# Global attention from a combined query-key weight, with its biases folded in, and the first own tile's layers begun inside it

## The chip, the cores and the metric

The kernel runs on all 8 cores of one Trainium2 chip (two dies, cores 0 to 3 and 4 to 7). Every core runs the same program on its own share of the tokens, with no exchange between cores. All arithmetic is float32. The metric is the device time in microseconds (us) of the slowest core. A core has five engines that run their own instruction streams and meet at semaphores: PE (TensorE, matmul), DVE (VectorE), ACT (ScalarE), POOL (GpSimd) and SP (SyncE, here only DMA issues).

## The reference

For one sequence `x` of T = 2048 tokens with 128 channels:

```
mod = silu(c) @ wmod                  # six vectors of 128: sa, ca, ga, sb, cb, gb
h = layernorm(x) * (1 + ca) + sa
q, k, v = h @ Wq + bq, h @ Wk + bk, h @ Wv + bv        # one head of width 128
scores = q @ k.T / sqrt(128), causal mask
m = max over ALL scores;  e = exp(scores - m);  w = e / (sum over ALL of e)
x = x + ga * (w @ v)                  # ga, gb: pushed to at least 0.25 in size
h = layernorm(x) * (1 + cb) + sb
for 6 layers:                         # 16 heads of 64, windows of 32, look-back one window
    h = local_attention(shift(h)) + h;  h = gated_ffn(shift(h)) + h
out = x + gb * h
```

The softmax of the first attention has one maximum and one sum for the whole 2048 x 2048 matrix, so every core needs all scores once for the sum, and then the scores of its own queries again for its own outputs. The layers that follow look back only 32 tokens (and shift by one), so a core computes its own tokens and some of those ahead of them.

## The kernel before, in words

A core's stream is OWN = 512 tokens in four tiles of 128, of which the last USED = 451 are needed. The arena is one large SBUF buffer that the phases share; `ps` is PSUM, eight banks of 512 columns.

**Preparation.** SP loads the own tokens (`own_x`), then all 2048 tokens in four pieces, then the weights `wq`, `wk`, `wv` and the biases, masks and tables; ACT's queue loads `c`, the identity and `wmod`. DVE computes LayerNorm statistics of 20 tiles (4 own, 16 of the sequence): `statistics` (L944), `deviations` (L951 and a chain of nine small operations, L954 and L931 to L938) and `normalised` (L959) into `xntok`. PE transposes the tiles (L370, `normed`), ACT applies `1 + ca` and `sa` while it copies them to `hT` (`modulated`, L700). PE then projects by channel: five query and four key products of 512 columns (`by_channel`, L409), each of which ACT copies out with its bias (L706), and the values by token (`by_token`, L414), to which DVE adds the bias (L999). This lasts until the first score chunk at L447.

**The sum over all scores.** CHUNKS is 24 pieces of up to 1024 queries for one tile of 128 keys. They go key tile by key tile: for key tiles 0 to 7 one chunk of 1024 and one of 1024 down to 128; for key tiles 8 to 15 one chunk each, of 1024 down to 128. For each, PE makes the scores in one of three pairs of banks (L447), DVE adds the diagonal mask (L1009, where there is a diagonal), reduces to a maximum by partition (L1010) and negates it (L1011), and ACT takes the exponential with its sum (L734). PE may begin chunk i when ACT has done chunk i - 3.

**Own attention.** For each key tile s: `own_scores` (PE, 451 columns, L458), mask (DVE, L1023), exponential (ACT, L742) and the product with the values (PE, L476), which accumulates in bank 7 over 16 key tiles. Six banks hold scores, so PE runs four key tiles ahead. The global maximum goes over PE twice (L370 and L468), the sum once (L481).

**From the attention to the layers.** DVE adds the attention to `x1` (L1035), PE transposes all four tiles, DVE normalises tile 0 (`normalised_stream(1, ...)`), PE transposes it back, ACT writes `xa` (`before_layers`, L746) and the shifted input `xs` (L758, L759). Then come the layers' iterations, a hand-written order over 20 (layer, tile) elements on every engine: element e's projections (L495), norms (L1069 to L1130), scores (L551), values (L576), head maps and the FFN, with element n + 1's projections inside the iteration of element n. POOL does rotations, norms and softmax subtractions of these (L1277 to L1311). Tiles 1 to 3 are normalised by DVE inside the first iteration (`normalised_stream(2, ...)`), and element 1 needs them: its projection waits for `xa` of tiles 1 to 3.

## Time and profile before

| what | us |
|---|---|
| median of 3 runs | 513.89 (513.26 to 516.62) |
| the profiled execution, its own time | 516.47 |
| its span, slowest core (core 3) | 514.7 |
| spans of the eight cores | 511.1 to 514.7 |
| PE busy in the span | 448.8 (87%) |
| DVE, ACT, POOL busy in the span | 381.5, 385.4, 236.8 |
| first score chunk to the end of the sum (L447 to the last L1011) | 30.9 to 70.4 |
| own attention, to the update of x1 | 69.6 to 95.8 |
| first projection of the layers, first of element 1 | 100.9, 124.1 |

Times within the execution are counted from the first instruction of the span. The span is 1.8 us shorter than the execution's own time, since what lies before the first and after the last instruction is not in it. A float32 matmul appears as two records in the trace, a transpose as one. Waits of an engine stand in brackets behind the instruction that waited, with the releaser.

### The profile page before, as it was taken

The numbers are of one execution on the slowest core, as the hardware profiler recorded it, in microseconds if no ns is written. First come the engines' busy times: TensorE is split into PE (matmuls) and PEld (weight loads), VectorE is DVE, ScalarE is ACT, GpSimd is POOL, SyncE is SP. The second block draws the span as 40 slices with busy tenths as digits, with TensorE's granted clock in tenths as the row PEclk, the third lists the DMA queues.
The fourth block names the chain that finished last, engine by engine and source line by source line (L and its number), as shares of the span: only waits on it lengthen the run. The fifth ranks groups of instructions, "written<-read, shape, count | busy, mean of one in ns | idle before, by whom it ended". The sixth has DMA issues, their size and how long they took to land.

```text
span 514.7 us, 10963 instructions; the slowest of 8 cores (511.1 to 514.7 us)
## 1 busy us (share of the span) xinstructions
PE 448.8 (87%) x3620; PEld 307.8 (60%) x3620; DVE 381.5 (74%) x943; ACT 385.4 (75%) x762; POOL 236.8 (46%) x223
## 2 busy tenths in 40 slices
PE   3899989637799989779999999999999999998874
PEld 3354435215476766546667667677676776776763
DVE  5657774385798866688888789789888889879622
ACT  1635564134589988758999989999998999998874
POOL 2000000034765644386576576566565666646500
PEclk9988999776899999889999999999999999999995
DMA  7666000000000000600000600051002300000000
GB/s 171 169 213 201 1 1 1 0 0 0 1 6 8 2 2 2 204 10 3 2 2 8 202 10 1 2 181 37 3 1 84 123 1 1 3 1 1 3 1 15
DMA packets 21283, 21.57 MB, mean 42 GB/s; under 512 B 7278, under 2 KB 19180, under 8 KB 20332
## 3 DMA queue, kind: packets, MB, share of 16 engines
q1 hardware_dynamic: 20796, 20.41, 13.1%
q10 hardware_dynamic: 432, 0.46, 0.5%
q8 instruction: 30, 0.49, 0.4%
q14 instruction: 25, 0.20, 0.1%
HBM read 20.67 MB, written 0.20 MB: 41 GB/s over the span
## 4 chain that ended last, share of the span: by engine, by line
PE 60%; DVE 24%; issue 9%; ACT 3%; POOL 2%; DMA 1%; DVEq 1%; SPq 0%; ACTq 0%; POOLq 0%
PE ps L370 11%; PE ps L495 9%; PE ps L624 6%; PE ps L447 6%; PE ps L551 5%; PE ps L576 5%; PE ps L603 4%; PE ps L592 4%; DVE small L1094 4%; PE ps L644 3%; PE ps L458 2%; PE ps L476 2%; DVE small L1155 2%; DVE arena L1183 2%; DVE small L1087 1%
## 5 line engine op out<-in xcount | busy, mean ns | idle before, releaser
L370 PE MATMUL ps<-ident,arena 128*128 128x128 f32 x568 | 96.9, 295 | 38.9 <-DVE arena L1183 15.5
L370 PEld LDWEIGHTS ps<-ident,arena 128*128 128x128 f32 x568 | 68.1, 148 | 73.6 <-DVE arena L1183 23.4
L495 PE MATMUL ps<-wqkvb,arena 128*128 128x512 f32 x156 | 81.8, 628 | 6.3 <-issue 4.4
L1305 POOL TENSOR_TENSOR arena<-arena,small 128x512 f32<-128x512 f32 (+1 forms) x38 | 37.2, 978 | 75.9 <-DVE small L1147 75.9
L1298 POOL TENSOR_TENSOR arena<-arena,small 128x512 f32<-128x512 f32 x38 | 48.6, 1296 | 46.5 <-DVE small L1112 46.5
L1277 POOL TENSOR_TENSOR arena<-tabb,scl 128x256 f32<-128x256 f32 x20 | 14.8, 738 | 95.2 <-PE ps L370 95.2
L1285 POOL TENSOR_TENSOR arena<-arena 128x512 f32<-128x512 f32 x38 | 47.8, 1279 | 19.9 <-DVE arena L1070 19.9
L1291 POOL TENSOR_TENSOR arena<-arena 128x512 f32<-128x512 f32 x40 | 50.8, 1269 | 8.3 <-DVE arena L1080 8.3
L576 PE MATMUL ps<-arena 64*128 64x256 f32 x304 | 47.9, 441 | 2.6 <-ACT arena L817 2.3
L551 PEld LDWEIGHTS ps<-KT,QTz 128*64 128x64 f32 x1120 | 37.2, 142 | 20.5 <-ACT QTz L804 14.0
L804 ACT ACTIVATE QTz<-ps 64x512 f32<-64x512 f32 (+1 forms) x76 | 42.4, 558 | 4.9 <-PE ps L370 3.9
L551 PE MATMUL ps<-KT,QTz 128*64 128x64 f32 x1120 | 42.3, 229 | 3.6 <-ACT KT L792 2.6
L823 ACT ACTIVATE arena<-ps 128x1024 f32<-128x1024 f32 x38 | 38.7, 1019 | 2.6 <-PE ps L576 2.0
L592 PEld LDWEIGHTS ps<-arena,wqkvb 128*64 128x64 f32 x608 | 32.8, 137 | 13.0 <-issue 12.9
L1311 POOL TENSOR_TENSOR arena<-arena,small 128x512 f32<-128x512 f32 (+1 forms) x38 | 37.2, 979 | 6.3 <-DVE small L1156 6.2
L603 PE MATMUL ps<-arena,wob 128*128 128x128 f32 x304 | 39.3, 283 | 0.0
L447 PE MATMUL ps<-arena 128*128 128x512 f32 (+3 forms) x80 | 36.5, 607 | 1.8 <-ACT ps L734 1.8
L495 PEld LDWEIGHTS ps<-wqkvb,arena 128*128 128x128 f32 x156 | 25.8, 196 | 19.9 <-issue 16.9
L603 PEld LDWEIGHTS ps<-arena,wob 128*128 128x128 f32 x304 | 35.6, 192 | 3.3 <-ACT arena L829 3.3
L592 PE MATMUL ps<-arena,wqkvb 128*64 128x128 f32 x608 | 37.4, 276 | 0.0
L576 PEld LDWEIGHTS ps<-arena 64*128 64x128 f32 x304 | 29.7, 209 | 12.3 <-ACT arena L817 6.8
L624 PE MATMUL ps<-arena,w1b 128*128 128x128 f32 (+1 forms) x228 | 35.6, 298 | 1.3 <-ACT arena L845 1.3
(131 smaller groups left out, 889.8 us busy)
## 6 DMA issues: line engine op xcount, KB each, us to landing
wqkvb<-in_L_ffn_Wqkv SPq DMA_DIRECT2D x6, 1536.0 KB, 8.7
wob<-in_L_ffn_Wo SPq DMA_DIRECT2D x6, 512.0 KB, 8.6
w1b<-in_L_ffn_W SPq DMA_DIRECT2D x6, 341.0 KB, 3.3
arena<-const_own_mask SPq DMA_DIRECT2D x1, 1216.0 KB, 9.0
arena<-in_L_attn_x SPq DMA_DIRECT2D x4, 256.0 KB, 7.8
w2b<-in_L_ffn_W SPq DMA_DIRECT2D x12, 64.0 KB
tabb<-const_rotary SPq DMA_DIRECT2D x1, 512.0 KB, 9.3
arena<-in_L_wmod ACTq DMA_DIRECT2D x1, 384.0 KB, 7.2
```

Source lines behind the costliest of these rows:

```text
L370: return nc.tensor.transpose(o, i, ident[0:n, 0:n])
L447: last = mm(ps[:, o + c0:o + c0 + w], kT0[:, P * s:P * s + P], qT0[:, OWN + q0 + c0:OWN + q0 + c0 + w], start=True, stop=True)
L495: return mm(o, xs[e % 2][:, W:], wqkvb[:, w:w + 512], start=True, stop=True)
L551: last = mm(sc[h][64 * (w % 2):64 * (w % 2) + 64, o:o + 64], Qz[:, p, w, :], K3[:, p, W * w:W * w + NK], start=True, stop=True)
L576: last = mm(yp[h][:, o:o + 256].rearrange("p (a m) -> p a m", a=PR // 2), xw[e % 2][rows, P * par:P * par + P], half_of(pT, e, h)[rows, :] ...
L592: last = mm(o.rearrange("p (w q) -> p w q", w=4), wqkvb[:, w:w + DH], y4[:, :, j // 2, j % 2, :], start=True, stop=True)
L603: last = mm(op, wob[:, w:w + P], half_of(osb, e, h)[:, P * p:P * p + P], start=(h == 1 and p == 0), stop=(h == 0 and p == PR // 2 - 1))
L624: last = mm(o[0:kn, P * j:P * j + P], w1b[:, w:w + kn], xnT, start=True, stop=True)
L804: last = A(Qz[DH * r:DH * r + DH, :, w:, r, :], q4[DH * r:DH * r + DH, :, w:], ACT.Copy)
L1285: G.tensor_tensor(q_, q_, half_of(qsn, 0, h), ALU.add).then_inc(S["g_qr%d" % h], 1)
L1291: G.tensor_tensor(k_, k_, half_of(ksn, 0, h), ALU.add).then_inc(S["g_kr%d" % h], 1)
L1298: G.tensor_tensor(q_, q_, rk[e % 2][:, 8 * h:8 * h + 8][:, :, None].broadcast_to([P, H // 2, DH]), ALU.mult).then_inc(S["g_qn%d" % h], 1)
```

## The change

**Weights.** Layer-normed tokens sum to zero over channels, so with z = xn + 1 the sum of z over the 128 channels is 128, and any bias can be written into the weight: `wp` = (1 + ca) W + (1/128) ones * ((sa - 1 - ca) W + b), for q, k and v at once. DVE makes `gB`, a broadcast of (sa - 1 - ca)/128 (`v_w` 1); PE multiplies it with the three weights (384 columns); DVE forms `wp` in two operations; PE transposes the q and k parts and multiplies them to `wqk0`. So scores = z' wqk0 z.

**Projections.** `hT` is xn transposed plus one (`raised`, ACT). No query projection is left, and no value projection of the sequence: `keys_mapped` makes `uT` = wqk0 z (four products of 512 columns instead of nine, and the 16 value products of 128 columns are gone). The attention multiplies the exponentials with the tokens themselves (`xntok`, to which POOL adds one in place, 128x2048, one instruction) and `wvm` is applied to the 128-channel result (one product of 67 and one of 384 columns).

**LayerNorm.** `roots` on ACT (Ln, Exp) and three DVE operations take the place of the nine-operation chain. The own tokens are loaded last, and their statistics, normalisation and transposes are spread over chunks 5 to 18 of the sum; those of the last two pieces of the sequence over chunks 1 to 4.

**Chunks.** CHUNKS is ordered by blocks of 1024 queries: first key tiles 0 to 7 against queries 0 to 1023 (1024 down to 128 columns, all with a diagonal), then 0 to 7 against queries 1024 to 2047 (eight of 1024), then key tiles 8 to 15 (1024 down to 128). The first eight need only the first two pieces of the tokens. Total columns and count are as before.

**Own attention in two parts.** N0 = 67 queries of own tile 0 are done first, for all 16 key tiles in three groups (`first_scores`, banks 6, 7 and 1), then NR = 384 queries of tiles 1 to 3, key tile by key tile (`rest_scores`), with only two score banks (`2 - s % 2`). Inside the second part tile 0 goes on to its LayerNorm, `xa`, `xs`, projections and norms (element 0 of the layers).

```
-CHUNKS = [(s, q, min(2 * BANK, T - q)) for s in range(NT) for q in range(P * s, T, 2 * BANK)]
+UNUSED = OWN - USED
+N0, NR = P - UNUSED, OWN - P
+CHUNKS = [(s, max(P * s, b), b + 2 * BANK - max(P * s, b)) for b in range(0, T, 2 * BANK)
+          for s in range((b + 2 * BANK) // P)]
+        FIRST_KEYS = [(6, range(15, 9, -1)), (7, range(9, 4, -1)), (1, range(4, -1, -1))]
...
+            sp.dma_start(wmod_s[:, 0:2 * P], wmod[:, 0:2 * P]).then_inc(s_wmod[0], 16)
+            tokens(1, x[0, 0:512, :])
+            for j, w in enumerate((wq, wk, wv)):
+                sp.dma_start(wall[:, P * j:P * j + P], w).then_inc(s_w, 16)
+            tokens(2, x[0, 512:1024, :])
+            for j, b in enumerate((bq, bk, bv)):
+                sp.dma_start(ball[:, P * j:P * j + P], b.partition_broadcast(P)).then_inc(s_w, 16)
+            for j in (3, 4):
+                tokens(j, x[0, 512 * (j - 1):512 * j, :])
+            tokens(0, xo)
...
                 last.then_inc(t_s, 1)
-                if i == 0:
-                    pe.wait_ge(v_v, 4)
+                if i == 1:
+                    normed(3, b6)
+                elif i == 2:
+                    pe.wait_ge(v_mod, 1)
+                    normed(4, b7)
+                elif i == 3:
+                    keys_mapped(3, b6)
+                elif i == 4:
+                    keys_mapped(4, b7)
+                elif i == 5:
+                    pe.wait_ge(a_u, 3)
+                    pe.wait_ge(s_x[0], 16)
+                    for t in range(OT):
+                        last = tr(b6[:, P * t:P * t + P], xtok[:, t, :])
+                    last.then_inc(t_x1t, 1)
+                elif i == 17:
+                    pe.wait_ge(a_u, 4)
+                    normed(0, b7)
...
+            def first_scores(g):
+                b, keys_ = FIRST_KEYS[g]
+                for j, s in enumerate(keys_):
+                    last = mm(bank(b)[:, N0 * j:N0 * j + N0], uT[:, P * s:P * s + P], hT[:, UNUSED:P],
+                              start=True, stop=True)
+                last.then_inc(t_o0, 1)
+            def rest_scores(s):
+                if s < 2:
+                    pe.wait_ge(*((a_o0, len(FIRST_KEYS)) if s else (a_e, NC - 1)))
                 else:
-                    pe.wait_ge(a_oe, s - 5)
+                    pe.wait_ge(a_oe, s - 1)
+                mm(bank(2 - s % 2)[:, 0:NR], uT[:, P * s:P * s + P], hT[:, P:OWN], start=True, stop=True)\
+                    .then_inc(t_os, 1)
...
+            for s in range(NT):
+                pe.wait_ge(a_oe, s + 1)
+                mm(bank(0)[:, 0:NR], xntok[:, OT + s, :], Er[s % 4], start=(s == 0), stop=(s == NT - 1)).then_inc(t_av, 1)
+                if s + 2 < NT:
+                    rest_scores(s + 2)
+                if s == 0:
+                    pe.wait_ge(a_z, 1)
+                    mm(bank(3)[:, P:P + N0], wvm, zs0, start=True, stop=True).then_inc(t_o, 1)
+                elif s == 1:
+                    pe.wait_ge(v_x1, 1)
+                    tr(bank(3)[:, 2 * P:3 * P], x1[:, 0:P]).then_inc(t_x1t, 1)
...
+                elif s == 6:
+                    queries(0, 0)
+                    queries(0, 1)
+                elif s == 7:
+                    windows(0)
+                    keys(0, 1)
+                elif s == 8:
+                    keys(0, 0)
+            pe.wait_ge(a_z, 2)
+            mm(bank(1)[:, 0:NR], wvm, zsR, start=True, stop=True).then_inc(t_o, 1)
...
-            for n in range(-1, E + 1):
+            for n in range(0, E + 1):
...
+            link(V.scalar_tensor_tensor(out=wp, in0=ball, scalar=1.0 / P, in1=bank(4)[:, 0:3 * P],
+                                        op0=ALU.mult, op1=ALU.add))
+            V.scalar_tensor_tensor(out=wp, in0=wall, scalar=ca1, in1=wp, op0=ALU.mult, op1=ALU.add).then_inc(v_w, 1)
...
+            G.tensor_scalar(xntok[:, OT:, :], xntok[:, OT:, :], 1.0, None, ALU.add).then_inc(g_init, 1)
+            pool.wait_ge(t_x1t, 2)
```

PE's stream between the first LayerNorm and the second chunk, before. `L370` are transposes of normalised tokens (`arena`), `L409` the query and key projections, `L414` the values, `L447` the chunks; a name in brackets is the semaphore waited for.

```order
L409 MATMUL ps<-arena 128x512 [waits v_mod,a_hT,a_x1,s_wl]
L409 MATMUL ps<-arena 128x512 [waits a_hT] x2
L409 MATMUL ps<-arena 128x512 [waits a_hT,a_qk] x2
L370 MATMUL ps<-ident,arena 128x128 x3
L409 MATMUL ps<-arena 128x512 [waits a_hT,a_qk] x4
L414 MATMUL ps<-arena 128x128 [waits a_qk]
L414 MATMUL ps<-arena 128x128 x3
L414 MATMUL ps<-arena 128x128 [waits v_v]
L447 MATMUL ps<-arena 128x512 [waits a_hT,a_qk]
L447 MATMUL ps<-arena 128x512
L447 MATMUL ps<-arena 128x512 [waits v_v]
```

The same place after the change. `L396` is `gB` times the weights, the second pair of `L381` transposes `wp`, `L418` makes `wqk0`, `L408` is `keys_mapped`, `L437` the chunks.

```order
L396 MATMUL ps<-arena 128x384 [waits v_w,s_w]
L381 MATMUL ps<-ident,arena 128x128 [waits v_xn,s_id]
L381 MATMUL ps<-ident,arena 128x128 [waits v_w]
L418 MATMUL ps<-arena 128x128 [waits a_w]
L408 MATMUL ps<-arena 128x512 [waits a_hT,a_w]
L408 MATMUL ps<-arena 128x512 [waits a_hT]
L437 MATMUL ps<-arena 128x512 [waits a_u]
L437 MATMUL ps<-arena 128x512
L437 MATMUL ps<-arena 128x512 [waits a_u]
L437 MATMUL ps<-arena 128x384
L381 MATMUL ps<-ident,arena 128x128 [waits v_xn]
L381 MATMUL ps<-ident,arena 128x128 x3
```

Nine products of 512 columns and four value groups have become one of 384, one of 128 and two of 512 ahead of the first chunk; the transposes of the last two pieces and two more products of 512 stand between chunks.

PE's stream at the end of the own attention, before: `L458` scores and `L476` values of a key tile; then the transposes of `x1`, tile 0 normalised, and `L495`, element 0's projections.

```order
L476 MATMUL ps<-arena 128x451 [waits a_oe]
L458 MATMUL ps<-arena 128x451 [waits a_oe]
L476 MATMUL ps<-arena 128x451 [waits a_oe] x5
L370 MATMUL ps<-ident,x 128x128 [waits v_x1]
L370 MATMUL ps<-ident,x 128x128 x3
L370 MATMUL ps<-ident,arena 128x128 [waits v_xn2]
L495 MATMUL ps<-wqkvb,arena 128x512 [waits s_wqkv,pa_xs,g_init]
L495 MATMUL ps<-wqkvb,arena 128x512 [waits s_wqkv,pa_xs]
```

After, in the middle of the loop over key tiles: `L659` is exponentials by tokens and `L472` the scores two key tiles on; `L505` are element 0's projections.

```order
L659 MATMUL ps<-arena 128x384 [waits a_oe]
L472 MATMUL ps<-arena 128x384 [waits a_oe]
L505 MATMUL ps<-wqkvb,arena 128x512 [waits s_wqkv,pa_xs] x2
L659 MATMUL ps<-arena 128x384 [waits a_oe]
L472 MATMUL ps<-arena 128x384 [waits a_oe]
L381 MATMUL ps<-ident,arena 128x128 [waits pa_xs]
L381 MATMUL ps<-ident,arena 128x128
L505 MATMUL ps<-wqkvb,arena 128x512 [waits s_wqkv,pa_xs]
L659 MATMUL ps<-arena 128x384 [waits a_oe]
L472 MATMUL ps<-arena 128x384 [waits a_oe]
L505 MATMUL ps<-wqkvb,arena 128x512 [waits s_wqkv,pa_xw,pa_xs]
```

Element 0's four projections have moved from behind the last key tile to between key tiles 6 and 9, and the scores now wait for the exponential one key tile back instead of six back.

DVE's stream in the same stretch, before: `L1023` masks own scores, `L1035` updates `x1`, the chain up to `L938` and `L959` is tile 0's LayerNorm, `L1069` and `L1070` rotate element 0's queries.

```order
L1023 TENSOR_TENSOR ps<-ps,arena 128x451 [waits t_os] x12
L1032 TENSOR_SCALAR small<-small 128x1 [waits v_ch]
L1035 SCALAR_TENSOR_TENSOR x<-ps,small,x 128x451 [waits a_x1,t_av,v_ch]
L944 BN_STATS small<-ps 128x6 [waits t_x1t]
L951 BN_AGGR small<-small 128x2 [waits v_ch]
L938 SCALAR_TENSOR_TENSOR small<-small 128x1 [waits v_ch]
L959 TENSOR_SCALAR arena<-ps,small 128x128 [waits v_ch]
L1069 TENSOR_TENSOR arena<-ps,arena 128x512 [waits pt_pq0,pg_tab,s_lnp,s_tab]
L1070 TENSOR_TENSOR arena<-ps,arena 128x512
```

After: `L1114` masks the scores of a key tile, `L1176` and `L1177` rotate the queries, `L1186` and `L1187` the keys, `L1194` sums query squares.

```order
L1114 TENSOR_TENSOR ps<-ps,arena 128x384 [waits t_os] x3
L1176 TENSOR_TENSOR arena<-ps,arena 128x512 [waits pt_pq0,pg_tab,s_lnp,s_tab]
L1177 TENSOR_TENSOR arena<-ps,arena 128x512
L1114 TENSOR_TENSOR ps<-ps,arena 128x384 [waits t_os]
L1176 TENSOR_TENSOR arena<-ps,arena 128x512 [waits pg_tab,pt_pq1]
L1177 TENSOR_TENSOR arena<-ps,arena 128x512
L1114 TENSOR_TENSOR ps<-ps,arena 128x384 [waits t_os] x2
L1186 TENSOR_TENSOR arena<-ps,arena 128x512 [waits pg_tab,pa_sqk1]
L1187 TENSOR_TENSOR arena<-ps,arena 128x512
L1114 TENSOR_TENSOR ps<-ps,arena 128x384 [waits t_os]
L1194 TENSOR_REDUCE small<-arena 128x8 [waits pa_sqq0]
L1194 TENSOR_REDUCE small<-arena 128x8 [waits pa_sqq1]
```

The masks, which PE's next key tile waits for through ACT, now stand in line behind element 0's rotations and reductions, each of which waits for its own projection.

## Rows read from the trace of the kernel before

**Rows 1.** The page, the granted clock in 40 slices of the span.

```profile
PEclk9988999776899999889999999999999999999995
```

**Rows 2.** Busy by stage: us; PE, PEld, DVE, ACT, POOL; clock; DMA share, GB/s.

```profile
31.00:70.00 39.00, 36.80 (x82) 15.79 (x82) 29.58 (x64) 21.53 (x45) 0.00 (x0) 0.87 0.28 90
70.00:95.00 25.00, 25.00 (x69) 12.13 (x67) 11.19 (x25) 11.02 (x21) 0.00 (x0) 1.00 0.00 1
95.00:116.00 21.00, 7.60 (x19) 3.03 (x18) 14.42 (x46) 5.41 (x13) 5.54 (x6) 0.72 0.00 0
...
150.00:500.00 350.00, 323.00 (x3099) 238.86 (x3099) 281.09 (x661) 310.11 (x617) 206.52 (x189) 0.97 0.11 33
```

**Rows 3.** Timeline, preparation: start, us, engine, line, operation, [idle before].

```profile
4.85 1.12 PE L370 MATMUL ps<-ident,arena 128*128 128x128 f32 x4 [4.85 <-DMA ident<-const_eye]
...
14.37 5.17 PE L409 MATMUL ps<-arena 128*128 128x512 f32 x6 [0.86 <-DMA small<-in_L_attn_bv]
...
33.31 0.30 DVE L1009 TENSOR_TENSOR ps<-ps,arena 128x128 f32<-128x128 f32 x1 [1.48 <-PE ps L447]
```

**Rows 4.** Groups by line, 0 to 31 us: count, busy, mean ns, idle before.

```profile
L706 ACT ACTIVATE arena<-ps,small 128x512 f32<-128x512 f32 x9 | 6.2, 689 | 4.4 <-PE ps L409 4.4
L959 DVE TENSOR_SCALAR arena<-arena,small 128x128 f32<-128x128 f32 x20 | 5.3, 341 | 0.1
...
L944 DVE BATCH_NORM_STATS2 small<-arena 128x6 f32<-128x128 f32 x20 | 4.4, 281 | 4.0 <-DMA arena<-own_x 3.3 <-DMA arena<-in_L_attn_x 0.6
```

**Rows 5.** DMA issues: KB each, us to landing.

```profile
arena<-const_own_mask SPq DMA_DIRECT2D x1, 1216.0 KB, 9.0
...
small<-in_L_attn_bv SPq DMA_DIRECT2D x1, 64.0 KB, 5.3
```

**Rows 6.** Groups by line, the chunks, 31 to 70.5 us.

```profile
L447 PE MATMUL ps<-arena 128*128 128x512 f32 (+3 forms) x80 | 36.5, 607 | 1.8 <-ACT ps L734 1.8
L1010 DVE TENSOR_REDUCE small<-ps 128x1 f32<-128x1024 f32 (+7 forms) x24 | 21.9, 911 | 0.9 <-PE ps L447 0.3
```

**Rows 7.** Clock within the chunks, columns as in rows 2.

```profile
31.00:34.00 3.00, 3.00 (x7) 1.26 (x7) 1.35 (x3) 0.00 (x0) 0.00 (x0) 0.81 0.71 232
54.00:58.00 4.00, 3.85 (x10) 1.36 (x8) 2.50 (x8) 2.67 (x8) 0.00 (x0) 0.83 0.00 0
58.00:62.00 4.00, 3.51 (x10) 1.44 (x10) 3.39 (x7) 1.72 (x6) 0.00 (x0) 1.00 0.00 0
```

**Rows 8.** Timeline, the last eight chunks, first and last row.

```profile
62.50 0.30 DVE L1009 TENSOR_TENSOR ps<-ps,arena 128x128 f32<-128x128 f32 x1 [0.51 <-PE ps L447]
...
70.28 0.15 DVE L1011 TENSOR_SCALAR small<-small 128x1 f32<-128x1 f32 x1
```

**Rows 9.** Groups by line, own attention, 70 to 95 us.

```profile
L458 PE MATMUL ps<-arena 128*128 128x451 f32 x32 | 14.7, 551 | 0.4 <-ACT ps L734 0.4
...
L742 ACT ACTIVATE arena<-ps,small 128x451 f32<-128x451 f32 x16 | 9.9, 637 | 10.3 <-PE ps L476 10.1 <-DVE ps L1023 0.2
L1023 DVE TENSOR_TENSOR ps<-ps,arena 128x451 f32<-128x451 f32 x16 | 9.9, 633 | 9.8 <-PE ps L458 9.8
```

**Rows 10.** Timeline, from the attention to element 1.

```profile
95.14 0.69 DVE L1035 SCALAR_TENSOR_TENSOR x<-ps,small,x 128x451 f32<-128x451 f32 x1 [2.90 <-PE ps L476]
...
100.86 3.72 PE L495 MATMUL ps<-wqkvb,arena 128*128 128x512 f32 x4 [1.40 <-issue]
...
119.67 1.96 PE L551 MATMUL ps<-KT,QTz 128*64 128x64 f32 x32 [0.28 <-ACT QTz L804]
...
124.11 3.04 PE L495 MATMUL ps<-wqkvb,arena 128*128 128x512 f32 x4 [1.89 <-ACT arena L759]
```

**Rows 11.** The chain that ended last: four projections early, eight output products of an element.

```profile
23.90 3.43 PE ps L409 x8
...
187.04 1.98 PE ps L603 x16
```

**Rows 12.** The page, costliest groups: a POOL operation.

```profile
L1285 POOL TENSOR_TENSOR arena<-arena 128x512 f32<-128x512 f32 x38 | 47.8, 1279 | 19.9 <-DVE arena L1070 19.9
```

565 lines of the change are left out of this document (326 added, 239 removed).

## The prediction

> **What bounds the kernel now.** I read the page first, then busy time by stage, then the timeline at the places the change touches. PE is busy 87% of the span, and from 150 to 500 us it is busy 323 of 350 us at nearly the full clock [rows 2]. Nothing there changes, so the change can only move when that stretch begins. I therefore measure everything by one landmark: the first projection of element 1, at 124.11 us [rows 10], behind which the order of work on all engines is as before. What lies ahead of it is four stretches.
>
> Preparation ends when DVE begins the first chunk, at 33.31 us [rows 3]. The chunks end at 70.43 us, the end of the last negated maximum [rows 8]: 37.1 us, in which PE is busy 36.8 of 39 and DVE 29.6 [rows 2]. Own attention keeps PE busy for all of 25 us [rows 2], up to the update of x1 at 95.14 [rows 10]. Then, from 95 to 116 us, PE works 7.6 of 21 us at a mean clock of 0.72 [rows 2]: this is the single-file passage through LayerNorm, `xa`, projections and norms. From 70.43 to the landmark it is 53.7 us.
>
> Three sizes of the clock are in the rows. The three 512-column products at 14.37 us take 5.17 us, 1.72 each [rows 3], and four at 23.90 take 3.43, 0.86 each [rows 11]: the levels of 1.2 and 2.4 GHz. And from 31 to about 56 us the granted clock is 0.81, then 1.00 again at the same load [rows 7].
>
> **Preparation.** Removed ahead of the first chunk are seven 512-column products net, sixteen of 128 columns, nine copies of 0.69 us on ACT [rows 4], and LayerNorm of twelve tiles. In their place stands a chain. The last bias was landed when PE went on at 14.37 us [rows 3], 5.3 us after its issue [rows 5]; it is now issued ahead of three of the five token pieces. I take 9.5 us for its landing, between 8 (nothing but issue and 5.3 us of flight) and 14.4 (as before). The product with `gB`, 384 columns cold, is 1.3 us: 10.8. Meanwhile DVE does statistics of two pieces and a third (0.22 us a tile, pipelined, from 0.28 mean [rows 4]), waits for ACT's roots (two operations, 0.55 with the hand-overs) and normalises piece 1 by 12.5 (0.27 a tile, 5.3 us for 20 [rows 4]). Then: `wp` in two operations of 0.6, 13.8; piece 2, 14.9; its cold transposes 1.1 (four took 1.12 at 4.85 us [rows 3]), 16.0; ACT 0.7, and the copy of `wqk0` 0.4 to 17.2; two cold products of 1.72, 20.7. DVE in that time waits for ACT's second roots (20.4), then has 0.6 of deviations and 8 tiles of 0.27 to do: 23.1. With 0.8 for some ten hand-overs the first chunk starts on DVE at 23.9 instead of 33.3: **-9.4 us**, between -12.8 (weights early, PE warm sooner) and -4.5 (bias landing as before). The masks are issued no later than before (at 10.0), and land 9.0 us after [rows 5], ahead of this.
>
> **Chunks.** The columns are the same, 17408, 29.0 us at 1.67 ns each (0.86 us per 512), of PE's 36.5 with the slow clock in it; so are DVE's 24 reductions, 21.9 us [rows 6]. PE gets 4.4 us more: two products of 0.86 and four groups of transposes of 0.66. ACT gets about 4.5 us, which fits: it is busy 21.5 of 39 [rows 2]. DVE gets 3.0 us more. In the eight shrinking chunks at the end DVE, not PE, sets the pace: 7.9 us from 62.50 to 70.43, plus 1.7 for the one just before, 9.6 for eight [rows 8] against 7.7 on PE. The new order has two such groups. In the first, PE's insertions fill its slack (PE 11.4 in all, of which 1.7 lie ahead of DVE's start): 10 to 11 us. The eight full chunks between have no diagonal: PE 13.7 at full clock, 16.9 at 0.81; DVE 14.6 with what it got. The last group is 9.6, or 10.5 with a slow clock in part. Sum 34.2 to 38.5; with the slow clock over the eight full chunks and part of the last group, as its start near 31 us and its 25 us of length before would have it, 37.6: **+0.5 us**, bounds -3 and +3.5.
>
> The Trainium skill, "TensorE: Matmul & The Clock Gate", in its part on the HAM clock gate, says of a peak-current limiter that it takes a die to 13/16 of the clock once three of its cores run dense matmuls, and "holds it while the load lasts". The trace agrees with the level (0.81 from 31 us) and disagrees with the hold: it ended near 56 us under the same load [rows 7], though in the page's slices a dip returns near 210 us [rows 1]. By the rows the layers stay at their clock; what it would be by the rule is the last rival.
>
> **Own attention and the passage behind it.** PE's work from the end of the chunks to the last key tile: 16 score and 16 token products of 384 columns, 0.64 us each (25.0 us of busy PE in rows 2 hold 32 products of 451 columns and a few small ones, 0.76 each; each is two overlapping records [rows 9]), 20.5; two sets of 16 narrow products of 67 columns. Eight products of 128 columns take 1.98 us, 0.25 each [rows 11]; half of that, 0.13, is the lower bound and 0.25 the upper, since the 128-column weight load stays. I take 0.20: 3.2 each, of which 1.4 lie ahead of the end of the chunks, so 5.0. Element 0's four projections 3.4; `wvm`, small products and transposes 1.5. Together 30.4. Waits: 1.0 ahead of the first exponentials; 0.5 where ACT writes `xa` and `xs` ahead of exponential 6; and 1.9 in key tiles 11 to 15, where masks (0.56 by columns from 0.63 [rows 9]) stand behind rotations and reductions on DVE (0.69 each [rows 10]): DVE has 19 us of work in the loop, PE 25, but the two-bank coupling lets a late mask stop PE. So the last key tile ends 33.8 us after the chunks.
>
> What is left in single file then: copy and `wvm` 1.3, update of x1 0.6, transposes 0.5, statistics behind one `normed_keys` 1.2, roots 0.6, `queries_kept` 1.2, scores 1.1, transposes 1.1, `xa` 0.7, flag and shift 0.9: 9.4 us. That makes 43.2, and 1.3 for hand-overs 44.5 instead of 53.7: **-9.2 us**. Bounds: -14 if narrow products cost 0.13, DVE never stops PE and hand-overs are nothing; -2 if the masks stall PE 0.4 us per key tile as well.
>
> POOL's one addition over 2048 columns is not in the trace; a two-operand one of 512 takes 1.28 [rows 12], so 5.1 at most. It starts about 7 us ahead of the end of the chunks and is needed 3 us after it: hidden, with 5 us to spare. Free of cost too is the own tokens' late LayerNorm: its DVE time is counted in the chunks.
>
> **Clock behind the landmark.** Element 0's scores took 1.96 us for what later takes 1.1, and the four products at 124.11 took 3.04 [rows 10] instead of 1.7. With shorter gaps ahead of it PE should be at the upper level sooner: **-0.9 us**, between 0 and -3.
>
> **Sum.** -9.4 + 0.5 - 9.2 - 0.9 = -19.0. Against the profiled execution's 516.47 (span 514.7 and 1.8 around it) that is 497.5. That execution lies 2.6 above the median of 513.89; the saving applies to both, so the forecast is 494.9 us.
>
> **Rivals.**
> (a) The 0.81 clock lasts through the own attention, since the dense work now starts 10 us sooner and has fewer gaps. For it: no row shows what ends it. Against: it ended under load at 56 us on its own [rows 7], and own attention now begins near 61. Price: 30.4 us of PE work / 0.81 is +7.1, and 2 more in the chunks: 504.
> (b) The two score banks and the queues on DVE and ACT couple PE key tile by key tile. Before, six banks let it run four ahead and DVE and ACT each wait 10 us in this stretch [rows 9]. If mask 0.56, exponential 0.58, scores 0.64 and hand-overs 0.3 followed each other for each tile, 2.1 instead of 1.28, that is 13 us, less the stalls I have counted: 505.
> (c) The first chunk does not come early, because biases land as before or DVE's insertions stand in a row: -4.5 instead of -9.4, 500.
> (d) Slower: the 0.81 clock, once on, is held while the load lasts, through the layers; the skill's rule would do this. It decides from the point where nothing releases it ahead of the layers, and the change removes most of the idle stretch at 95 to 116. PE's 323 us from 150 to 500 [rows 2] would become 399; of the 76 us more I let 14 vanish in waits that PE has now: 494.9 + 62 = 557. Against: rows 7, and 1.00 in 70 to 95 us with PE busy throughout [rows 2].
>
> **How the numbers follow.** Chances: forecast 0.72, (a) 0.10, (b) 0.08, (c) 0.08, (d) 0.02. The time is that of the forecast, 494.9. Its terms rarely miss all on one side: 488 to 501; to hold 8 in 10 the range takes in (c) and (a): 488 to 504. About 1% (5 us) is what a measurement of this kernel tells from no change. Faster by more needs under 508.8: all cases but (d), and (a) and (b) together with (c): 0.94. Within 1%: 0.04. Slower: 0.02.
>
> **What would show it.** In the changed kernel's profile: DVE's first chunk operation at 23.9 us (range 20.5 to 28.8), the end of the chunks near 61.5, element 1's first projection near 106, PE without a wait over 1 us in the loop over key tiles but for tiles 11 to 15, and from there to the end the same length as before, 390.6 us less up to 3. A wait of PE on `g_init` would say that POOL's addition is not hidden. I am wrong if own attention is longer than before by the masks' waits, if the granted clock in 60 to 90 us is 0.81, or if the stretch behind the landmark has a different length.

## The result and the profile after

The changed kernel takes 506.99 us (median of 5 runs), the kernel before 513.96 beside it: ratio 0.987, 95% interval 0.985 to 0.989. A second measurement gave 507.58 us, ratio 0.990 (0.986 to 0.993). It is faster, by 1.3% and by 1.0% in the two measurements, and not by the 3.7% forecast; 507 us lies above the range of 488 to 504. One of its five runs (564.13 us, one die at a mean clock of 0.80 to 0.83) is left out of the comparison.

The profiled execution took 506.99 us; its slowest core is again core 3, span 505.1 (the eight: 500.5 to 505.1). By the landmarks of the prediction (the end of the chunks is taken here where DVE begins to reduce the 24 maxima, within 0.1 us of the end that the prediction used, so 37.0 and 53.8 stand for its 37.1 and 53.7):

| core 3, us | before | forecast | after |
|---|---|---|---|
| DVE's first chunk operation | 33.3 | 23.9 | 30.6 |
| chunks | 37.0 | 37.6 | 36.3 |
| end of chunks to element 1's first projection | 53.8 | 44.5 | 48.3 |
| from there to the end | 390.6 | 389.7 | 390.0 |
| span | 514.7 | 495.7 | 505.1 |

The page's granted clock, to be set beside [rows 1]: the two 8s of the third and fourth slice (26 to 51 us) are gone, so there is no stage of 0.81 in the chunks. Of the four low slices from the eighth on, around the passage, two are left.

```profile
PEclk9999999978999999779999999999999999999995
```

Busy by stage, columns as in [rows 2]. From 9 to 13 us the DMA engines, which had the token pieces to bring, moved 21 to 22 GB/s.

```profile
9.00:11.00 2.00, 0.37 (x2) 0.28 (x2) 1.10 (x7) 0.00 (x0) 0.00 (x0) 1.00 0.10 22
11.00:13.00 2.00, 0.00 (x0) 0.00 (x0) 0.45 (x8) 0.51 (x2) 0.00 (x0) 1.00 0.09 21
13.00:18.00 5.00, 1.65 (x2) 0.50 (x2) 0.99 (x5) 0.00 (x0) 0.00 (x0) 1.00 0.78 210
...
102.00:116.00 14.00, 7.64 (x58) 5.63 (x58) 6.41 (x20) 5.78 (x12) 4.82 (x4) 0.72 0.00 0
```

DMA issues (KB each, us to landing), to be set beside [rows 5]. The three biases were issued at 3.58, 4.12 and 4.59 us, so they landed near 10.0, 12.9 and 15.4.

```profile
arena<-in_L_attn_x SPq DMA_DIRECT2D x4, 256.0 KB, 9.3
...
arena<-own_x SPq DMA_DIRECT2D x1, 256.0 KB, 13.3
...
arena<-in_L_attn_bq SPq DMA_DIRECT2D x1, 64.0 KB, 6.4
arena<-in_L_attn_bk SPq DMA_DIRECT2D x1, 64.0 KB, 8.8
arena<-in_L_attn_bv SPq DMA_DIRECT2D x1, 64.0 KB, 10.8
```

The timeline of the preparation, first PE, then DVE.

```profile
15.41 1.65 PE L396 MATMUL ps<-arena 128*128 128x384 f32 x2 [6.04 <-DMA arena<-in_L_attn_bv]
...
23.86 3.78 PE L408 MATMUL ps<-arena 128*128 128x512 f32 x4 [0.52 <-ACT arena L758]
```

```profile
16.97 0.87 DVE L1012 BATCH_NORM_STATS2 small<-arena 128x6 f32<-128x128 f32 x4 [5.52 <-DMA arena<-in_L_attn_x]
...
18.48 1.11 DVE L1032 TENSOR_SCALAR arena<-arena,small 128x128 f32<-128x128 f32 x4
19.51 0.55 DVE L1059 SCALAR_TENSOR_TENSOR arena<-arena,ps 128x384 f32<-128x384 f32 x1
20.09 0.62 DVE L1061 SCALAR_TENSOR_TENSOR arena<-arena,small 128x384 f32<-128x384 f32 x1
...
30.58 0.30 DVE L1085 TENSOR_TENSOR ps<-ps,arena 128x128 f32<-128x128 f32 x1 [0.74 <-PE ps L437]
```

Two waits end within 1.6 us of each other. PE's product with `gB` waits 6.04 us for the last bias and is done at 17.06. DVE waits 5.52 us, until 16.97, for the third token piece, whose statistics stand in its stream ahead of the normalisation of pieces 1 and 2, so it comes to the first operation of `wp` (`L1059`) only at 19.51: of the two, the wait for the piece ends last. Everything behind keeps its forecast length, about 7 us late: `wp` is complete at 20.7 (forecast 13.8), the mapped keys at 27.6 (20.7), the first chunk at 30.6 (23.9).

The passage: the narrow products (28 of their 32 records; the first four begin ahead of the window of this row) and the maximum, the only waits of PE in the loop over key tiles, and the masks of that loop (groups by line, 71 to 102 us). POOL's addition over 2048 columns took 5.37 us and was hidden.

```profile
65.83 3.29 PE L463 MATMUL ps<-arena 128*128 128x67 f32 x28
68.95 0.27 PE L381 MATMUL ps<-ident,small 128*1 128x128 f32 x1
```

```profile
PE ps L659 <- ACT arena L794: 1.4, 2, 0.7
PE ps L491 <- ACT arena L788: 0.3, 1, 0.3
```

```profile
L1114 DVE TENSOR_TENSOR ps<-ps,arena 128x384 f32<-128x384 f32 x16 | 9.0, 564 | 9.2 <-PE ps L472 9.0
```

```profile
59.15 5.37 POOL L1453 TENSOR_SCALAR arena<-arena 128x2048 f32<-128x2048 f32 x1 [54.89 <-PE ps L381]
```

And its end, first PE, then DVE, then ACT, where `L1012` is the statistics of tiles 1 to 3, `L1237` the `normed_keys` of element 0 and `L857` its queries:

```profile
101.39 0.91 PE L659 MATMUL ps<-arena 128*128 128x384 f32 x2 [0.75 <-ACT arena L794]
...
109.71 1.98 PE L561 MATMUL ps<-KT,QTz 128*64 128x64 f32 x32 [3.78 <-ACT QTz L857]
...
115.10 1.22 PE L505 MATMUL ps<-wqkvb,arena 128*128 128x512 f32 x1 [1.72 <-ACT arena L812]
```

```profile
103.83 0.62 DVE L1137 SCALAR_TENSOR_TENSOR x<-ps,small,x 128x384 f32<-128x384 f32 x1 [0.71 <-PE ps L680]
106.36 0.69 DVE L1237 TENSOR_TENSOR arena<-arena,small 128x512 f32<-128x512 f32 x1 [1.91 <-POOL arena L1430]
106.97 0.69 DVE L1012 BATCH_NORM_STATS2 small<-ps 128x6 f32<-128x128 f32 x3
```

```profile
108.04 0.30 ACT L738 ACTIVATE small<-small 128x3 f32<-128x3 f32 x1 [3.17 <-DVE small L1017]
...
108.48 2.40 ACT L857 ACTIVATE QTz<-ps 64x512 f32<-64x512 f32 x4
```

The transposes of `x1` were done at 105.1, but DVE's next instruction was a `normed_keys` that waited for POOL until 106.36. ACT in turn had its four copies of queries behind the roots of these statistics.

### The profile page after: what moved, and what is told of

Read it like the earlier page. It is cut to its first block, busy times and chain, and to the rows that moved or that the text cites. A ratio compares the mean times of both kernels' runs of the same rounds, so it can differ in the third digit from the quotient of the medians.

```text
span 505.1 us, 11034 instructions; the slowest of 8 cores (500.5 to 505.1 us)
## 1 busy us (share of the span) xinstructions
PE 437.3 (87%) x3652; PEld 305.9 (61%) x3652; DVE 375.9 (74%) x928; ACT 383.0 (76%) x774; POOL 241.9 (48%) x223
## 4 chain that ended last, share of the span: by engine, by line
PE 45%; DVE 28%; issue 14%; ACT 4%; POOL 4%; DMA 2%; SPq 1%; DVEq 1%; ACTq 0%; POOLq 0%
PE ps L381 10%; PE ps L634 6%; PE ps L505 6%; PE ps L561 4%; PE ps L586 4%; DVE small L1201 4%; PE ps L654 3%; DVE small L1262 3%; DVE small L1086 2%; PE ps L613 2%; DMA arena<-in_L_attn_x 2%; PE ps L602 2%; PE ps L437 2%; DVE arena L1176 2%; DVE small L1254 2%
## 5 line engine op out<-in xcount | busy, mean ns | idle before, releaser
L381 PE MATMUL ps<-ident,arena 128*128 128x128 f32 x570 | 97.5, 292 | 27.3 <-DVE arena L1290 16.4
L381 PEld LDWEIGHTS ps<-ident,arena 128*128 128x128 f32 x570 | 67.8, 147 | 60.7 <-DVE arena L1290 23.6
L505 PE MATMUL ps<-wqkvb,arena 128*128 128x512 f32 x156 | 79.3, 610 | 3.7 <-issue 2.0
L1444 POOL TENSOR_TENSOR arena<-arena,small 128x512 f32<-128x512 f32 (+1 forms) x38 | 37.1, 975 | 78.8 <-DVE small L1254 78.8
L561 PEld LDWEIGHTS ps<-KT,QTz 128*64 128x64 f32 x1120 | 36.7, 140 | 23.6 <-ACT QTz L857 17.2
L586 PE MATMUL ps<-arena 64*128 64x256 f32 x304 | 44.4, 414 | 4.2 <-ACT arena L870 4.2
L857 ACT ACTIVATE QTz<-ps 64x512 f32<-64x512 f32 (+1 forms) x76 | 42.3, 557 | 5.3 <-PE ps L381 4.4
L602 PEld LDWEIGHTS ps<-arena,wqkvb 128*64 128x64 f32 x608 | 32.8, 137 | 13.0 <-issue 12.9
L1450 POOL TENSOR_TENSOR arena<-arena,small 128x512 f32<-128x512 f32 (+1 forms) x38 | 37.1, 976 | 6.3 <-DVE small L1263 6.2
L876 ACT ACTIVATE arena<-ps 128x1024 f32<-128x1024 f32 x38 | 38.6, 1016 | 1.7 <-PE ps L586 1.0
L505 PEld LDWEIGHTS ps<-wqkvb,arena 128*128 128x128 f32 x156 | 25.7, 194 | 16.8 <-issue 13.3
L1237 DVE TENSOR_TENSOR arena<-arena,small 128x512 f32<-128x512 f32 x40 | 28.4, 710 | 9.9 <-POOL arena L1430 9.0
L1246 DVE TENSOR_TENSOR arena<-ps,maskb 128x512 f32<-128x512 f32 (+1 forms) x38 | 24.5, 644 | 14.6 <-PE ps L561 14.6
L586 PEld LDWEIGHTS ps<-arena 64*128 64x128 f32 x304 | 27.4, 193 | 12.9 <-ACT arena L870 8.0
```

The source lines that it names most:

```text
L381: return nc.tensor.transpose(o, i, ident[0:n, 0:n])
L505: return mm(o, xs[e % 2][:, W:], wqkvb[:, w:w + 512], start=True, stop=True)
L561: last = mm(sc[h][64 * (w % 2):64 * (w % 2) + 64, o:o + 64], Qz[:, p, w, :], K3[:, p, W * w:W * w + NK], start=True, stop=True)
L586: last = mm(yp[h][:, o:o + 256].rearrange("p (a m) -> p a m", a=PR // 2), xw[e % 2][rows, P * par:P * par + P], half_of(pT, e, h)[rows, :] ...
L602: last = mm(o.rearrange("p (w q) -> p w q", w=4), wqkvb[:, w:w + DH], y4[:, :, j // 2, j % 2, :], start=True, stop=True)
L857: last = A(Qz[DH * r:DH * r + DH, :, w:, r, :], q4[DH * r:DH * r + DH, :, w:], ACT.Copy)
```

## The experiments

Each was profiled and timed. The stage times below are medians over the eight cores of the profiled execution, taken at the same landmarks: first chunk operation, chunks, passage (end of chunks to element 1's first projection). The first four (bias_row, plain_loads, bias_queue, tail_order) and the last, before_again, ran on one chip, on which the kernel before took 517.5 us; on the two chips of the others it took 513.3. So ratios from different chips can differ by more than their intervals say; where it matters, stage times or kernels on the same chip are compared. The changed kernel itself was not timed on the chip of the first four.

| label | us | ratio (95%) | first chunk | chunks | passage |
|---|---|---|---|---|---|
| the changed kernel | 506.99 | 0.987 (0.985 to 0.989) | 29.0 | 36.3 | 48.3 |
| bias_row | 502.73 | 0.973 (0.970 to 0.975) | 22.9 | 38.1 | 48.3 |
| plain_loads | 504.73 | 0.976 (0.974 to 0.978) | 23.8 | 38.1 | 48.3 |
| bias_queue | 508.81 | 0.984 (0.982 to 0.986) | 27.8 | 38.4 | 48.3 |
| tail_order | 507.48 | 0.980 (0.977 to 0.982) | 28.3 | 37.2 | 45.7 |
| changed_again | 507.58 | 0.990 (0.986 to 0.993) | 28.3 | 36.3 | 48.2 |
| six_broadcasts | 513.15 | 0.999 (0.997 to 1.001) | 34.3 | 36.3 | 48.3 |
| element0_late | 514.77 | 1.002 (1.000 to 1.005) | 28.7 | 36.3 | 55.2 |
| three_mends | 495.36 | 0.965 (0.962 to 0.968) | 22.9 | 36.3 | 43.9 |
| tail_mends | 501.92 | 0.978 (0.976 to 0.979) | 27.3 | 36.3 | 43.9 |
| mends_again | 496.04 | 0.966 (0.964 to 0.968) | 23.3 | 36.3 | 43.9 |
| warmed | 496.01 | 0.966 (0.964 to 0.968) | 23.6 | 36.3 | 43.9 |
| before_again | 517.46 | 1.001 (0.999 to 1.003) | 34.3 | 36.3 | 53.1 |

**bias_row: the biases without broadcasts.** Each bias is one row of 512 bytes in one partition, and PE adds it by a product with a single row of 1/128; `wp` then needs one operation of DVE.

```
-sp.dma_start(ball[:, P * j:P * j + P], b.partition_broadcast(P)).then_inc(s_w, 16)
+sp.dma_start(ball[0:1, P * j:P * j + P], b.rearrange("(a d) -> a d", a=1)).then_inc(s_w, 16)
...
-mm(bank(4)[:, 0:3 * P], gB, wall, start=True, stop=True).then_inc(t_mod, 1)
+mm(bank(4)[:, 0:3 * P], gB, wall, start=True, stop=False)
+mm(bank(4)[:, 0:3 * P], mrow[0:1, :], ball[0:1, :], start=False, stop=True).then_inc(t_mod, 1)
```

> Changed kernel, but the three biases come as one row of 512 bytes each and PE adds them with a one-row product; no partition broadcast is left. Theory 1 (a broadcast transfer of 64 KB is served at the pace of one DMA engine, some 2.6 us, and the token pieces queue behind three of them): the product with the weights starts near 8 to 9 us instead of 15.4, pieces 3 and 4 are landed by 10 to 11 us, DVE's first chunk operation comes near 25 us instead of 30.6, and the time falls by 4 to 6 us, to about 502. Theory 2 (it is the volume or the number of transfers ahead in the queue, whatever their form): landing of pieces 3 and 4 stays near 16 us and the time within 1 us of 507.

The first chunk comes at 22.9 us, 6.2 us earlier than in the first profile of the changed kernel and 5.5 earlier than in changed_again. Windows of core 3, the first of them for 9 to 13 us:

```profile
9.00:13.00 4.00, 3.38 (x6) 1.18 (x7) 3.75 (x23) 0.51 (x2) 0.00 (x0) 1.00 1.04 308
31.00:40.00 9.00, 8.27 (x25) 4.10 (x24) 6.72 (x24) 5.39 (x13) 0.00 (x0) 0.93 0.26 80
40.00:50.00 10.00, 10.00 (x22) 4.16 (x21) 8.58 (x17) 6.64 (x14) 0.00 (x0) 0.85 0.71 241
```

DMA moves 308 GB/s where it moved 22. The second and third row show what makes the chunks 1.8 us longer than the 36.3 of the changed kernel: a stage of a lower clock. The edit need not have brought it back: bias_queue and tail_order, whose first chunk is no earlier than that of changed_again, have it as well, and the four profiles of these variants that show it all come from the same chip.

**plain_loads: the same bytes, no repeats.** The broadcasts are replaced by loads of `wq`, `wk`, `wv`, 64 KB each, at the same place on the same queue, so the kernel leaves the biases out.

```
-for j, b in enumerate((bq, bk, bv)):
-    sp.dma_start(ball[:, P * j:P * j + P], b.partition_broadcast(P)).then_inc(s_w, 16)
+for j, b in enumerate((wq, wk, wv)):
+    sp.dma_start(ball[:, P * j:P * j + P], b).then_inc(s_w, 16)
```

> Changed kernel, but the three bias broadcasts are replaced by three plain loads of 64 KB (of wq, wk, wv) at the same place of the queue: the biases are left out of the computation and numbers that are no biases stand in for them. Theory 1 (form of the broadcast): bias landing near 8 us, chunks from about 25 us, time 4 to 6 us lower. Theory 2 (bytes and place in the queue): the same bytes at the same place, so no change within 1 us.

First chunk at 23.8 us, and 312 GB/s from 9 to 13 us (core 6). So it is not the 64 KB, nor the place in the queue, but 128 reads of the same 512 bytes. Why repeated reads are slow no run shows.

**bias_queue: the broadcasts on ACT's queue.** They are taken out of SP's stream and issued by ACT:

```
+for j, b in enumerate((bq, bk, bv)):
+    act.dma_start(ball[:, P * j:P * j + P], b.partition_broadcast(P)).then_inc(s_w, 16)
```

> Changed kernel with the three broadcasts issued from ACT's queue behind wmod, everything else alike. Theory 1: the broadcasts still take 2.6 us one after the other and the last lands near 11 to 13 us, but pieces 3 and 4 no longer wait behind them and land near 9 to 10; the time falls by 2 to 4 us. Theory 2: same landing, time within 1 us of 507.

The last bias lands about 1.1 us earlier:

```profile
14.28 1.65 PE L394 MATMUL ps<-arena 128*128 128x384 f32 x2 [5.17 <-DMA arena<-in_L_attn_bv]
```

But the token pieces, now on a queue of their own, take longer to land than before (median 11.7 us after issue, against 9.3): DVE waits until 14.64 us for the second piece, for which it waited until 9.86 in the changed kernel, where that piece stood ahead of the broadcasts. The first chunk comes at 27.8. That another queue would free the pieces was wrong. The Trainium skill, "DMA: Bandwidth & Descriptors", section "Issuing engines are not separate DMA queues", says that transfers run on the same 16 engines whoever starts them; the trace agrees, with its 11.7 us for pieces on SP's queue beside broadcasts on ACT's.

**six_broadcasts: twice the suspected cost.** Three more broadcasts of the same biases, into columns that are not yet in use; PE and DVE wait for them too.

```
+for j, b in enumerate((bq, bk, bv)):
+    sp.dma_start(E0[:, P * j:P * j + P], b.partition_broadcast(P)).then_inc(s_w, 16)
...
-pe.wait_ge(s_w, 96)
+pe.wait_ge(s_w, 144)
```

> Changed kernel with the three bias broadcasts issued twice, the second time into unused columns, so that six of 64 KB stand in the queue. Theory 1 (a broadcast is served at about 2.6 us each, one after the other): the product with the weights starts 7 to 8 us later, near 23 us, DVE's first chunk operation near 37, and the time is 7 to 8 us higher, slower than the kernel before. Theory 2 (bytes and places in the queue alone, 192 KB more at 250 to 300 GB/s): 0.7 us later and no more than 1 us slower.

```profile
9.00:13.00 4.00, 0.00 (x0) 0.00 (x0) 1.55 (x13) 0.51 (x2) 0.00 (x0) 1.00 0.68 27
13.00:17.00 4.00, 0.00 (x0) 0.00 (x0) 0.00 (x0) 0.00 (x0) 0.00 (x0) 1.00 0.98 30
17.00:21.00 4.00, 0.33 (x1) 0.33 (x2) 0.00 (x0) 0.00 (x0) 0.00 (x0) 1.00 1.02 234
```

The crawl at 27 to 30 GB/s lasts 4 us longer or more. First chunk 34.3 us, 6.0 later than in changed_again beside it, and 5.6 us in time: 2.0 us for each broadcast. That is less than expected; all else is unchanged. Note the DMA share: it is near 1.00 while 30 GB/s flow, and was 0.09 at 21 GB/s in the changed kernel. By itself it doesn't tell whether engines are held up.

**tail_order: DVE doesn't wait for POOL ahead of the statistics.** `normed_keys(0, 0)` is moved behind the LayerNorm of tiles 1 to 3.

> Changed kernel, but DVE does normed_keys(0, 0) behind the LayerNorm of tiles 1 to 3 instead of ahead of its statistics. Theory: statistics stood 1.9 us behind it, since it waits for POOL, so the passage from the last key tile to element 1's first projection falls from 13.0 to 11 us and the time by 1.5 to 2 us. Rival: keys_by_channel(0, 0) stands ahead of the transposes of tiles 1 to 3 on PE and then comes late instead, so nothing is gained (0 to -0.5 us).

```profile
106.61 0.70 DVE L1012 BATCH_NORM_STATS2 small<-ps 128x6 f32<-128x128 f32 x3 [0.64 <-PE ps L381]
```

The statistics follow the update of x1 (at 105.35 in that profile) by 1.3 us instead of 3.1; the passage is 2.5 us shorter. Chunks were 38.2 to 38.6 us on one die and 36.3 on the other. What it is worth in time can't be read from its 507.48 us, since the changed kernel was not timed on that chip.

**element0_late: element 0 out of the loop over key tiles.** Its projections, rotations, norms and sums are put behind the last key tile on PE, ACT and DVE, one line for each; nothing is left out. On PE:

```
-elif s == 6:
-    queries(0, 0)
-    queries(0, 1)
...
+queries(0, 0)
+queries(0, 1)
+windows(0)
...
```

> Changed kernel with one part undone: element 0's projections, rotations, squares and norms stand behind the last key tile again instead of inside the loop over key tiles. If having them inside is worth what my sum took (3.4 us of PE work moves out of the loop, but some 9 us of DVE and ACT work in single file comes behind it), the last key tile ends 3.5 to 6 us earlier and element 1's first projection comes 4 to 8 us later: time 4 to 8 us higher. Rival, that the two-bank coupling eats the gain: within 1.5 us of the changed kernel.

Key tiles are done 3.8 us sooner and element 1 begins 6.9 us later. So the work inside the loop costs 3.8 us there and is worth 6.9 in all: this part of the change does what its place promises, and is more than the whole gain of the changed kernel on that chip (514.77 against 507.58; before 513.28). In the profile one core of eight was 5 us worse still. Windows of core 0, then of core 4:

```profile
70.00:80.00 10.00, 9.73 (x54) 7.34 (x55) 4.12 (x14) 4.01 (x11) 0.74 (x1) 1.00 0.01 2
```

```profile
70.00:75.00 5.00, 5.00 (x30) 5.00 (x30) 0.36 (x3) 1.01 (x3) 0.00 (x0) 0.62 0.02 3
75.00:80.00 5.00, 5.00 (x13) 3.18 (x13) 0.85 (x3) 0.81 (x2) 0.00 (x0) 0.50 0.00 0
```

**three_mends: both misses taken away.** The bias rows, tail_order's edit, and more edits of order. On PE the second and third group of narrow scores go behind the transpose and the product that spread the maximum. On ACT the second half of element 0's queries (`queries_kept(0, 1)`) goes ahead of the roots of tiles 1 to 3, and in the preparation one copy of keys behind a set of roots.

```
 first_scores(0)
-first_scores(1)
 pe.wait_ge(a_e, NC - 2)
-first_scores(2)
 pe.wait_ge(v_mx, 1)
 tr(bank(0)[0:1, 0:P], mcol).then_inc(t_mx, 1)
+first_scores(1)
 pe.wait_ge(v_mx, 2)
 mm(bank(0)[:, 256:257], ones[0:1, :], mrow[0:1, 0:1], start=True, stop=True).then_inc(t_mx, 1)
+first_scores(2)
```

> Changed kernel with three causes of delay removed: biases as rows (as in bias_row), normed_keys(0, 0) behind the statistics of tiles 1 to 3 with queries_kept(0, 1) ahead of their roots, and the transposition of the maximum between the first and the second group of narrow scores instead of behind the third; the second roots also stand ahead of the first copy of uT. If these are the causes: first chunk operation at 22 to 23 us, end of the chunks to element 1 in 43.5 to 44.5 us instead of 48.3, time 9 to 12 us below the changed kernel, near the forecast's ratio of 0.963. If the rest of the miss is elsewhere: no better than bias_row by more than 2 us.

495.36 us, and every stage within 1.3 us of the forecast: 22.9 (forecast 23.9), 36.3 (37.6), 43.9 (44.5). That it lands so near the forecast's 494.9 is in part luck: this is another order of work than the one forecast, the end of the chunks to the last key tile is longer than counted (34.9 us for 33.8), what follows it shorter (9.1 for 10.7), and the chunks had none of the clock stage that was counted in. On PE and DVE of this kernel:

```profile
8.73 1.65 PE L396 MATMUL ps<-arena 128*128 128x384 f32 x2 [0.16 <-DMA arena<-in_L_attn_bv]
10.31 1.64 PE L397 MATMUL ps<-arena,small 1*128 1x384 f32 x2
```

```profile
97.16 0.69 DVE L1016 BATCH_NORM_STATS2 small<-ps 128x6 f32<-128x128 f32 x3 [0.64 <-PE ps L381]
...
98.43 0.69 DVE L1239 TENSOR_TENSOR arena<-arena,small 128x512 f32<-128x512 f32 x1 [0.23 <-POOL arena L1432]
```

**changed_again, tail_mends, mends_again: the same, set side by side.** The first is the changed kernel beside six_broadcasts, element0_late and three_mends; the second has three_mends' edits of order with the broadcasts kept; the third is three_mends once more.

> The changed kernel itself, unchanged, as the reference on the chip of this call. All theories: ratio to the kernel before 0.985 to 0.990, first chunk operation of DVE at a median of 29 us over the cores, 36.3 us of chunks where the granted clock is 1.00 and 38 to 39 where it is 0.81 in part, 48.3 us from the end of the chunks to element 1.

> The three edits of order behind the chunks without the one to the biases (these stay broadcasts, as in the changed kernel). In the kernel with all of the edits DVE's first chunk operation came at 22.9 us and element 1's first projection 43.9 us after the end of the chunks; the changed kernel has 28.3 to 29.0 and 48.2. Theory (preparation and passage add up): 28.3 to 29 us and 43.9 us here, the whole 4.3 us below the changed kernel, near 503 us, ratio 0.979. Rival (the edits only work together, for instance because an earlier start also brings the passage into another state of the clock): the passage is above 45 us here.

> The kernel with the bias rows and the three edits of order once more, on this chip, to be set beside the other two. Theory: first chunk operation 22.9 us, chunks 36.3 us at a granted clock of 1.00 or 38 us where a stage of 0.81 to 0.85 falls into them, passage 43.9 us, ratio to the kernel before 0.965 within 0.003. Rival (its 495.4 us were a gain of that chip): ratio above 0.972.

The two add up. Order alone: passage 43.9, 501.92 us. Bias rows on top, on the same chip: 496.04, 5.9 us less, though the median core's first chunk is only 4.0 us earlier (27.3 to 23.3). The slowest core decides, and with the broadcasts it was one of the latest: 30.1 us in a spread of 25.2 to 30.1, against 24.9 at most without. The passage is the same to 0.02 us on all eight cores.

**warmed: PE brought to the upper level ahead of its preparation.**

```
+def warming(k):
+    for _ in range(k):
+        mm(bank(7)[:, 0:P], ones, ones, start=True, stop=True)
...
+warming(8)
...
+warming(10)
```

> The same kernel with 18 products of 128 columns of ones on PE, into a bank that is not in use: 8 ahead of the wait for wmod and 10 ahead of the transposes of the second piece. They compute nothing that is used. In the kernel without them four records of keys_mapped took 3.78 us (the lower level, 1.2 GHz) and the ten transposes ahead of it 2.57. Theory (what is left of the preparation is PE at the lower level, and work ahead of it brings the upper one): the two take 1.9 and 1.5 us, DVE's first chunk operation comes 2 to 3 us earlier, at 20 to 21 us, and the whole is 2 us below the kernel without them. Rival 1 (the preparation is bound by DVE, whose normalisation of the last eight tiles ends at 20.1 us, or by the token pieces): less than 1 us earlier. Rival 2 (the added products come in PE's way): no earlier or later.

```profile
12.57 4.63 PE L386 MATMUL ps<-small 128*128 128x128 f32 x20
17.00 2.03 PE L381 MATMUL ps<-ident,arena 128*128 128x128 f32 x10
...
19.96 1.98 PE L415 MATMUL ps<-arena 128*128 128x512 f32 x4 [0.37 <-ACT arena L766]
```

The key products take 1.98 us instead of 3.78, so they are at the upper level, but the ten added products themselves took 4.63 us, ahead of transposes that could have begun sooner. The first chunk comes at 23.6 us, no earlier, and the time is the same, as the second rival had it. The first rival fits too: in this profile DVE is done with the normalisation of the last eight tiles at 23.19 us and begins the first chunk at 23.93, so a faster PE alone could have gained no more than 0.7 us there.

**before_again: the kernel before, a second profile.**

> The kernel before, unchanged, profiled once more. Its first profiled execution took 516.47 us, 2.6 us above the median of its runs, and the stage at a granted clock of 0.81 lay in it from 31 to 56 us. Theory (the 2.6 us are such a stage, which falls on the chunks or not): a profiled execution near 514 us has chunks of 36 us or less at 1.00, with DVE's first chunk operation at 33 to 34 us and 53.5 us from the end of the chunks to element 1 as before. Rival (they lie in the layers): chunks are 37 us again, and the stretch behind element 1's first projection is 2 to 3 us shorter than 390.6 us.

Neither theory fits. The granted clock was 0.81 from 30 to 50 us on core 1:

```profile
30.00:40.00 10.00, 10.00 (x37) 5.90 (x36) 6.41 (x11) 2.41 (x4) 0.00 (x0) 0.81 0.41 135
40.00:50.00 10.00, 10.00 (x23) 4.54 (x22) 7.51 (x14) 5.70 (x11) 0.00 (x0) 0.81 0.61 213
```

Its die has chunks of 36.6 us; the other, whose cores were back at 1.00 by 50 us, 35.9 to 36.0. The stretch behind element 1 is 388.8 us on the slowest core and 386.6 to 388.8 on all; in the first profile it was 387.1 to 389.5 on seven cores and 390.6 on core 3, the one that the forecast was built on. So where the 2.6 us of that execution over its median lay is not settled, but two things are on record. Core 4 ended only 0.5 us before core 3, with the latest landmark of all (125.87 us), so the stretch behind is not the whole of it. And the mean clock of the cores, by its median, was 0.952 in that execution, as it is in the executions of 517.5 us (0.953), and 0.964 in those of 513.3: the excess goes with stages of a lower clock, and no execution near 513 us was profiled.

## Why the prediction was wrong, point by point

The sum was -19.0 us. On core 3's span it came to -9.6 (514.7 to 505.1), and -9.5 between the two profiled executions. Between the medians it is -7.0, as the profiled execution of before lay 2.6 us above its median. I had taken the whole saving off the median; it was true of this one execution only. Of the 12.1 us that are missing, 6.7 are the preparation, 3.7 the passage, 0.3 the stretch behind, 2.6 this base; the chunks gave back 1.3.

**Preparation: the step that failed is "I take 9.5 us for its landing, between 8 and 14.4".** It landed at 15.4, outside the bounds. I read the 5.3 us to landing of one bias [rows 5] as a time of flight that several share. Part of it adds up: issued 0.5 us apart, the three landed 2.9 and 2.5 us apart, the last after 10.8 us, and three more cost 2.0 us each. The second effect wasn't in the forecast at all: token pieces behind them were held up (9.3 us to landing; 5.3 in plain_loads), while DVE has the statistics of piece 3 ahead of the normalisation of pieces 1 and 2. By the timeline `wp` could have begun at 17.1 on account of the bias and began at 19.5 on account of the piece, so some 2.4 of the 6.7 us are the piece's (an estimate from these two times). The chain behind was right, piece by piece: with the broadcasts gone the first chunk came at 22.9. Rival (c) named the place, but not the size: -4.5 against -2.7 measured.

**Chunks: right within its bounds, and by a part of its reason.** 36.3 us against 37.6. The stage of 0.81 that I had let run over eight full chunks was absent here. Where a lower clock is in the profile (bias_row, plain_loads, bias_queue, one die of tail_order) the chunks take 37.7 to 39.0 us on most cores. With nearly the same starts of the chunks it was in the profile of bias_row (22.9 us) and not in that of three_mends (22.9), in that of bias_queue (27.8) and not in that of changed_again (28.3), so the start doesn't decide it. The four that have it share a chip, the one on which the kernel before takes 517.5 us; the first profile of the changed kernel and the seven taken on the other two chips don't have it. What sets it off on that chip isn't shown. So the size of the term was off by a stage of the clock that the same start can have or lack. The rule of the Trainium skill cited in the prediction ("TensorE: Matmul & The Clock Gate", Part 1), by which the limit is held while the load lasts, is again not borne out: in bias_row core 3 was at 1.00 from 61 to 85 us, with PE busy 22.7 of 24, and in three_mends the same chunks ran at 1.00.

**Own attention and the passage: mechanism right, size off.** -5.5 against -9.2. Element 0 inside the loop is worth 6.9 us by element0_late. The feared coupling did not come: PE's waits for exponentials in the loop sum to 1.4 us (1.9 counted), though the masks stand behind rotations. With two score banks, the scores of a key tile wait for the exponential two tiles back (`rest_scores(s)` waits for `a_oe` of s - 1, so for tile s - 2), not one as said ahead of the prediction, and that was slack enough. Of the 3.8 us above the forecast's 44.5, 1.7 lie ahead of the end of the last key tile (35.5 us for 33.8) and 2.1 behind it: the single-file tail, counted at 9.4 and 1.3 of hand-overs, took 12.8 (102.30 to 115.10). Its items add up to 9.2 and not to the 9.4 written, so it was in truth 2.3 short. I had placed "statistics behind one `normed_keys`" at 1.2 us and had not asked what that `normed_keys` waits for: POOL, 1.91 us. tail_order gives 2.5 us for it. The 1.8 us from there to tail_mends (45.7 to 43.9) come with two more edits that were not tried apart, the maximum's transpose ahead of most narrow scores and `queries_kept` ahead of the roots; by three_mends' timeline about 0.6 of them lie ahead of the last key tile and the rest behind it. I had counted narrow products at 0.20 us; they took 0.23 (32 records in 3.69 us for sixteen), 1 us over both sets, within the bounds.

**Clock behind the landmark: off in sign.** -0.9 forecast; -0.6 on core 3, but the median core went from 388.2 to 390.0. The clock dips twice behind the landmark, in the first 35 us and again from 200 to 230 us, more so after the change. Core 5, whose stretch behind the landmark is 386.6 us in before_again and 390.5 in the changed kernel, in this order; the first row of each is the 35 us behind the landmark:

```profile
122.69:157.69 35.00, 30.13 (x260) 20.52 (x260) 28.18 (x60) 26.85 (x55) 23.78 (x22) 0.95 0.02 5
...
205.00:210.00 5.00, 2.79 (x14) 2.63 (x15) 3.59 (x12) 3.48 (x9) 2.85 (x3) 0.79 0.64 228
210.00:215.00 5.00, 5.00 (x57) 4.36 (x57) 2.66 (x7) 3.58 (x8) 0.93 (x1) 0.87 0.35 97
...
225.00:230.00 5.00, 4.66 (x27) 3.30 (x24) 2.62 (x7) 2.88 (x7) 3.68 (x4) 0.67 0.10 19
```

```profile
113.82:148.82 35.00, 30.14 (x239) 19.66 (x240) 26.81 (x56) 22.74 (x46) 21.75 (x20) 0.86 0.02 4
...
200.00:205.00 5.00, 3.48 (x18) 3.33 (x19) 3.10 (x9) 3.59 (x8) 3.55 (x3) 0.74 0.77 272
205.00:210.00 5.00, 4.84 (x54) 3.96 (x53) 3.33 (x8) 3.89 (x8) 0.32 (x2) 0.92 0.37 108
...
215.00:220.00 5.00, 2.98 (x13) 2.07 (x14) 4.20 (x8) 3.41 (x8) 4.21 (x5) 0.60 0.04 10
220.00:225.00 5.00, 4.66 (x28) 3.19 (x24) 3.21 (x6) 2.70 (x6) 3.50 (x3) 0.72 0.09 18
```

The clock missing from full is 1.8 us before (35 times 0.05) and 4.9 after (35 times 0.14) in the first rows, and 3.4 before (5 times 0.21, 0.13, 0.33) and 5.1 after (5 times 0.26, 0.08, 0.40, 0.28) in the others: 4.8 us more missing, where the stretch is 3.9 longer. The other cores go the same way: in the first profile of before, 5.3 to 8.5 us are missing behind the landmark on the six cores with 387.1 to 388.7 us, in the changed kernel 8.0 to 10.1 on all eight, with 389.5 to 390.5 (counted over the 370 us behind the landmark). Not every us missing counts alike: cores 2 and 3 of before miss 14.3 and 16.1, most of it in short stages of 0.81 from 250 us on, and take 389.5 and 390.6. Why the dips are longer was not tried, and that they are the cause is argued from the traces alone.

**The rivals.** (a) and (d), a clock of 0.81 through the own attention or the layers, didn't occur; (b) neither. POOL's addition cost nothing, but at 5.37 us it was longer than the "5.1 at most".

## What to carry to other kernels

A transfer's time to landing is a measure of one transfer in its surroundings: where a change puts several of the same kind in a row, or puts one ahead of what the path needs, charge each with its time of service, and charge those behind it too. One row broadcast by DMA into 128 partitions was better loaded as one row here and spread by a product of PE that cost 1.6 us. When an instruction is put ahead of the path's own on a queue, look up which engine it waits for; and take the saving off the median only if the profiled execution stands at it.

## What the runs showed of the hardware

Three broadcasts of a 512-byte row to 128 partitions ran at 21 to 30 GB/s, where as many bytes from different addresses ran at 312 GB/s among other traffic, and issued from ACT they slowed transfers of SP's queue as well (11.7 us to landing, 5.3 without them). The DMA share of such a stretch was 0.09 in one profile and 0.98 in another.

PE can fall to the lower level for a while at the turn from the chunks to the own attention, on a single core: core 4 of element0_late at 0.62 and 0.50 from 70 to 80 us, at full clock before, behind a wait of 0.37 us for the maximum and one of 0.33 us for exponentials. Core 0 has the same two waits and stays at 1.00, so what sets the fall off is open. Sixteen narrow products there took 5.82 us instead of 3.8, and the core lost 5 us to the other seven; core 6 of plain_loads lost as much (0.50 from 66 to 72 us). The slowest core sets the time, so such a core counts in full.

Whether a stage of 0.81 falls into the chunks of the changed kernel and its variants went with the chip: on one, four variants with their first chunk at 22.9 to 28.3 us (medians) all had it on one die at least, and took 37.7 to 39.0 us for the chunks on most cores; seven profiles on two other chips, first chunk at 22.9 to 34.3 us, took 36.3 us at 1.00 on every core.
